# Attention probabilities and values multiplied in fp32 instead of in fp16 high and low halves

## What was changed

Values stay fp32 (one array `V`, one part and the column of ones in 32 columns), ScalarE takes one exponential per unit, and one fp32 matmul multiplies it by the values. The `hi16` and `lo16` arrays, the casts and subtractions, and the splitting of the values go. The probabilities have eight slots instead of four, and `pv` is counted once per four units. The `keep_warm` matmuls inside the two unit loops go; those ahead of the loops stay. The expert products stand whole, once per four units, and not in halves.

```diff
-                def exps(i, first, n):
-
-                    if i >= 4:
-                        act.wait_ge(pv.sem, pv.at(s, first + i - 3))
-                    b = ring[evac.n % 3]
+                def exps(n, g, phase_groups, cols):
+
+                    if g == 0 and n >= 2:
+                        act.wait_ge(pv.sem, pv.at(s, phase_groups + n - 1))
                     act.wait_ge(filled.sem, filled.at(s, evac.n + 1))
-                    ins = nc.scalar.activation(probs[:, i % 4, 0:n], b[:, 0:n], ACT.Exp, bias=lift[:, 0:1], scale=ATT_SCALE)
-                    if first + i in DVE_HIGHS:
-                        evac.inc(ins)
-                    else:
-                        evac.inc(nc.scalar.activation(hi16[:, i % 4, 0:n], b[:, 0:n], ACT.Exp, bias=lift[:, 0:1], scale=ATT_SCALE))
+                    evac.inc(nc.scalar.activation(probs[:, (n % 2) * KVH + g, 0:cols], ring[evac.n % 3][:, 0:cols], ACT.Exp,
+                                                   bias=lift[:, 0:1], scale=ATT_SCALE))
...
-                def low(i, use, slot, n, high=False):
...
-                    if i not in POOL_LOWS:
-                        lows.inc(nc.vector.tensor_tensor(lo16[:, slot, 0:n], probs[:, slot, 0:n], hi16[:, slot, 0:n], ALU.subtract))
...
-                def values_product(i, slot, g, nq, vblk, blk, first, last):
-
-                    if i in POOL_LOWS:
-                        pe.wait_ge(pool_lows.sem, pool_lows.at(s, POOL_LOWS.index(i) + 1))
+                def values_product(n, g, exps_before, nq, vblk, blk, first, last):
+
+                    pe.wait_ge(evac.sem, evac.at(s, exps_before + KVH * n + g + 1))
+                    ins = nc.tensor.matmul(obank[blk % 2][VROWS * g:VROWS * (g + 1), 0:J * nq], V[:, vblk, g, :],
+                                           probs[:, (n % 2) * KVH + g, 0:J * nq], start=first, stop=last)
+                    if g == KVH - 1:
+                        pv.inc(ins)
...
-                    nc.tensor.matmul(dst, V3[:, vblk, g, :], hi16[:, slot, 0:J * nq], start=first, stop=False)
-                    pv.inc(nc.tensor.matmul(dst, V3[:, vblk, g, :], lo16[:, slot, 0:J * nq], start=False, stop=last))
...
-                    for i, (qt, g, kt) in enumerate(U):
-                        if i + 2 < len(U):
-                            scores_g(i + 2)
-                        if i in SECOND_G:
-                            second_half(SECOND_G.index(i) % 2)
-                        if i >= 5 and (qt == 0 or i > ENDS[qt - 1] + 3):
-
-                            keep_warm(1, obank[(qt + 1) % 2])
-                        first = g == 0 and kt == 0
-                        if first and qt >= 2:
+                    for n, (qt, kt) in enumerate(GLOBAL_GROUPS):
+                        if kt == 0 and qt >= 2:
                             pe.wait_ge(oparts_sb.sem, oparts_sb.at(s, qt - 1))
-                        values_product(i, i % 4, g, P, kt, qt, kt == 0, kt == qt)
+                        for g in range(KVH):
+                            if KVH * n + g + 2 < KVH * NG:
+                                scores_g((KVH * n + g + 2) // KVH, ((g + 2) % KVH,))
+                            values_product(n, g, 12, P, kt, qt, kt == 0, kt == qt)
...
+                        if n and ypsum.n < 12:
+                            second()
...
-                        if i in SECOND_L:
-                            second_half(SECOND_L.index(i) % 2)
-                        if i < 4:
-                            keep_warm(2)
...
-                        values_product(len(GLOBAL_UNITS) + i, i % 4, g, nq, b, b, True, True)
+                        for g in range(KVH):
+                            if KVH * b + g + 2 < KVH * NL:
+                                scores_l((KVH * b + g + 2) // KVH, ((g + 2) % KVH,))
+                            values_product(b, g, 12 + KVH * NG + 12, nq, b, b, True, True)
...
+                        for _ in range(SECOND_L[b]):
+                            second()
```

More of the change, by code:

```diff
@@ L41 @@
 W1_SCALE = 64.0
-PARTS = 3
 VROWS = 32
+SLOTS_P = 2 * KVH
 LOCAL = [(0, 96, 0), (96, 96, 64), (192, 96, 160), (288, 96, 256), (384, 96, 352), (480, 32, 384)]
-GLOBAL_UNITS = [(qt, g, kt) for qt in range(T) for g in range(KVH) for kt in range(qt + 1)]
-LOCAL_UNITS = [(b, g) for b in range(len(LOCAL)) for g in range(KVH)]
+GLOBAL_GROUPS = [(qt, kt) for qt in range(T) for kt in range(qt + 1)]
+NG, NL = len(GLOBAL_GROUPS), len(LOCAL)
+GROUPS = NG + NL
 EXPERTS = [[0, 1, E], [2, 3, 4], [5, 6, 7]]
@@ L108, in shape_constants @@
     for g in range(KVH):
-        for part in range(PARTS):
-            m[g, part * VD:(part + 1) * VD, g, :] = np.eye(VD)
+        m[g, 0:VD, g, :] = np.eye(VD)
     put("sum_parts", m.reshape(P, -1))
     return c
[L117 to L130, removed]
+RING_USES = 36 + KVH * GROUPS
+ENDS = [(q + 1) * (q + 2) // 2 - 1 for q in range(T)]
+SECOND_L = [1, 1, 1, 2, 2, 1]
+LN_STEPS, VEC_STEPS, L_STEPS, SETUP_A, SETUP_B = 14, 89, 57, 11, 22
 def program(nc, a, out, seqs=SEQS, dbg=None):
@@ L207, in program @@
         QKT = sb("QKT", [P, J + 1, LEN], F16)
[L208 to L212, removed]
+        V = sb("V", [P, NL, KVH, VROWS])
+        probs = sb("probs", [P, SLOTS_P, LEN])
         hidT = sb("hidT", [P, 3, HC, LEN])
@@ L334, in program @@
         squared = Signal("squared", 4)
-        values = Signal("values", 2)
+        values = Signal("values", 3)
         filled = Signal("filled", RING_USES)
         evac = Signal("evac", RING_USES)
[L338 to L341, removed]
+        pv = Signal("pv", GROUPS)
         oparts_sb = Signal("oparts_sb", T + 6)
@@ L495, in body @@
                     power(s - 1, l_pow_in, l_pow_out, small1[:, 1, :], small1[:, 0, :])
[L496 to L502, removed]
                 if l0:
-                    G = len(GLOBAL_UNITS)
-                    lows_of(0, [i for i in POOL_LOWS if i < G], 12, lambda i: J * P)
                     power(s, pow_in, pow_out, small[:, R2, :], small[:, MS2, :])
-                    lows_of(G, [i for i in POOL_LOWS if i >= G], 12 + G + 12, lambda i: J * LOCAL[LOCAL_UNITS[i][0]][1])
                     norm_powers(s + 1)
@@ L575, in heads_copies, with oparts_copy @@
                         heads.inc(nc.scalar.activation(QKT[:, :, t * P:(t + 1) * P], as16(ring[t % 3]), ACT.Copy))
-                def exps(i, first, n):
-                    if i >= 4:
-                        act.wait_ge(pv.sem, pv.at(s, first + i - 3))
-                    b = ring[evac.n % 3]
+                def exps(n, g, phase_groups, cols):
+                    if g == 0 and n >= 2:
+                        act.wait_ge(pv.sem, pv.at(s, phase_groups + n - 1))
                     act.wait_ge(filled.sem, filled.at(s, evac.n + 1))
-                    ins = nc.scalar.activation(probs[:, i % 4, 0:n], b[:, 0:n], ACT.Exp, bias=lift[:, 0:1], scale=ATT_SCALE)
-                    if first + i in DVE_HIGHS:
-                        evac.inc(ins)
-                    else:
-                        evac.inc(nc.scalar.activation(hi16[:, i % 4, 0:n], b[:, 0:n], ACT.Exp, bias=lift[:, 0:1], scale=ATT_SCALE))
-                def oparts_copy(blk, nq, last_unit):
+                    evac.inc(nc.scalar.activation(probs[:, (n % 2) * KVH + g, 0:cols], ring[evac.n % 3][:, 0:cols], ACT.Exp,
+                                                   bias=lift[:, 0:1], scale=ATT_SCALE))
+                def oparts_copy(blk, nq, groups_done):
                     if oparts_sb.n >= 2:
                         act.wait_ge(osummed.sem, osummed.at(s, oparts_sb.n - 1))
-                    act.wait_ge(pv.sem, pv.at(s, last_unit + 1))
+                    act.wait_ge(pv.sem, pv.at(s, groups_done))
                     oparts_sb.inc(nc.scalar.activation(oparts[:, blk % 2, 0:J * nq], obank[blk % 2][:, 0:J * nq], ACT.Copy))
@@ L615, in body @@
                     heads_copies()
[L616 to L624, removed]
+                    for n, (qt, kt) in enumerate(GLOBAL_GROUPS):
+                        for g in range(KVH):
+                            if n == 0 and g == 1:
+                                act.wait_ge(gate_in.sem, gate_in.at(s, 1))
+                                gate_exp.inc(nc.scalar.activation(gd[:, 1, :], gd[:, 0, :], ACT.Exp))
+                            exps(n, g, 0, J * P)
+                            if g == 1 and n and n - 1 in ENDS:
+                                oparts_copy(ENDS.index(n - 1), P, n)
+                    oparts_copy(T - 1, P, NG)
                     gelus(HC)
@@ L632, in body @@
                     heads_copies()
[L633 to L643, removed]
+                    for b, (q0, nq, k0) in enumerate(LOCAL):
+                        for g in range(KVH):
+                            exps(b, g, NG, J * nq)
+                            if b and g == 1:
+                                oparts_copy(b - 1, LOCAL[b - 1][1], NG + b)
+                            if l1 and (b, g) == (1, 0):
```

(182 more changed lines are left out.)

## The computation

```python
def sdpa(q, k, v, mask):
    scores = jnp.einsum('bhqd,bhkd->bhqk', q, k) / np.sqrt(HD).astype(np.float32)
    scores = jnp.where(mask, scores, jnp.float32(-1e+30))
    probs = jax.nn.softmax(scores, axis=-1)
    return jnp.einsum('bhqk,bhkd->bhqd', probs, v)

def global_latent_attn(x, wq, w_kv_down, w_k_up, w_v_up, wo):
    ...
    causal = i[:, None] >= i[None, :]
    return merge_heads(sdpa(q, k, v, causal)) @ wo

def local_gqa_attn(x, wq, wk, wv, wo):
    ...
    mask = (diff >= 0) & (diff < WIN)
    return merge_heads(sdpa(q, k, v, mask)) @ wo
```

## Where the time went without the edit

| what | value |
|---|---|
| median of three runs | 3307.4 us |
| span of the profiled execution | 3319.2 us |
| TensorE (PE) busy | 2923.7 us, 88% |
| VectorE (DVE) busy | 1803.7 us, 54% |
| ScalarE (ACT) busy | 1785.0 us, 54% |
| GpSimd (POOL) busy | 520.4 us, 16% |
| fp16 value products, L1254 and L1255 | 384.2 and 374.6 us, 1024 records each |
| `keep_warm` matmuls, L1232 | 270.3 us, 752 records |

### Profiler output for the unedited kernel

The page is one execution under the profiler, slowest core; times in us unless marked ns, Lnnn a source line. Parts: engine busy times, 40 slices in busy tenths (PEclk is TensorE's granted clock), DMA queues, the critical chain, the costliest instruction groups (busy, mean ns, idle before and its releaser), DMA issues.

```text
span 3319.2 us, 51507 instructions
## 1 busy us (share of the span) xinstructions
PE 2923.7 (88%) x15254; PEld 1566.4 (47%) x15254; DVE 1803.7 (54%) x5752; ACT 1785.0 (54%) x3065; POOL 520.4 (16%) x518
## 2 busy tenths in 40 slices
PE   4999989898998989999899998989999899998973
PEld 2453544545454454544545444453544545454442
DVE  4455554655556565564655646465555655656552
ACT  3466555555655555565555655555655555655520
POOL 0101020111102111110111102111120111102015
PEclk9899999999899999999899988999999999999986
DMA  4000000000000000000000000000000000000002
GB/s 133 1 4 4 1 11 1 8 4 8 4 1 8 4 8 4 1 11 1 8 4 8 4 1 8 4 8 4 1 11 1 8 4 8 4 1 11 1 7 29
DMA packets 52790, 29.64 MB, mean 9 GB/s; under 512 B 16729, under 2 KB 49378, under 8 KB 52450
## 3 DMA queue, kind: packets, MB, share of 16 engines
q1 hardware_dynamic: 45538, 23.38, 2.6%
q0 software_dynamic: 6912, 2.18, 0.6%
HBM read 16.04 MB, written 10.63 MB: 8 GB/s over the span
## 4 chain that ended last, share of the span: by engine, by line
issue 45%; PE 42%; POOL 6%; DVE 3%; ACT 2%; DMA 1%; SPq 1%; POOLq 0%; ACTq 0%; DVEq 0%
PE bank L1218 9%; PE bank L1254 5%; PE bank L1244 5%; PE bank L1195 4%; POOL lo L502 4%; PE bank L1255 4%; PE bank L1232 3%; PE bank L1263 2%; PE bank L1303 2%; PE bank L1241 1%; PE bank L1278 1%; POOL small L484 1%; PE bank L1332 1%; SPq L416 1%; PE bank L1222 1%
## 5 line engine op out<-in xcount | busy, mean ns | idle before, releaser
L583 ACT ACTIVATE probs<-bank,lift 128x512 f32<-128x512 f32 (+2 forms) x1024 | 651.0, 636 | 561.3 <-PE bank L1244 558.2
L1218 PE MATMUL bank<-w,hidT 128*128 128x128 f32 x4608 | 676.4, 288 | 25.0 <-DVE acc L886 24.2
L1218 PEld LDWEIGHTS bank<-w,hidT 128*128 128x128 f32 x4608 | 571.9, 192 | 147.7 <-issue 102.0
L897 DVE TENSOR_TENSOR lo<-probs,hi 128x512 f16<-128x512 f32 (+2 forms) x768 | 478.1, 622 | 215.0 <-ACT hi L587 197.8
L502 POOL TENSOR_TENSOR lo<-probs,hi 128x512 f16<-128x512 f32 (+2 forms) x256 | 264.7, 1034 | 1742.3 <-ACT hi L587 1742.3
L565 ACT ACTIVATE hidT<-bank,b 128x512 f32<-128x512 f32 x576 | 371.4, 693 | 264.8 <-PE bank L1195 264.4
L587 ACT ACTIVATE hi<-bank,lift 128x512 f16<-128x512 f32 (+2 forms) x752 | 460.8, 613 | 0.0
L1254 PE MATMUL bank<-hi,V 128*32 128x512 f16 (+2 forms) x1024 | 384.2, 375 | 42.3 <-POOL lo L502 25.0
L1244 PE MATMUL bank<-QKT 32*128 32x512 f16 (+2 forms) x1024 | 380.3, 371 | 0.0
L1255 PE MATMUL bank<-lo,V 128*32 128x512 f16 (+2 forms) x1024 | 374.6, 366 | 0.0
L886 DVE SCALAR_TENSOR_TENSOR acc<-bank,cw,acc 128x128 f32<-128x128 f32 x512 | 173.2, 349 | 341.1 <-PE bank L1218 223.4
(11 more groups left out here) (209 smaller groups left out, 3414.3 us busy)
## 6 DMA issues: line engine op xcount, KB each, us to landing
x<-x_dram SPq DMA_DIRECT2D x17, 256.0 KB, 3.1
xn_d<-xn SPq DMA_DIRECT2D x16, 256.0 KB, 2.3
out_dram<-out_sb SPq DMA_DIRECT2D x16, 256.0 KB, 2.4
hidT<-in_L_ffn_w_dram SPq DMA_DIRECT2D x1, 2048.0 KB
slot_d<-entry,slot POOLq DMA_INDIRECT x128
w_a<-in_L_ffn_W_dram SPq DMA_DIRECT2D x1, 1024.0 KB, 9.7
w_b<-in_L_ffn_V_dram SPq DMA_DIRECT2D x1, 1024.0 KB, 8.9
out_dram<-zero_rows_dram SPq DMA_DIRECT2D x1, 1024.0 KB, 10.9
```

The lines of the kernel that those rows point to most:

```text
L583: ins = nc.scalar.activation(probs[:, i % 4, 0:n], b[:, 0:n], ACT.Exp, bias=lift[:, 0:1], scale=ATT_SCALE)
L897: lows.inc(nc.vector.tensor_tensor(lo16[:, slot, 0:n], probs[:, slot, 0:n], hi16[:, slot, 0:n], ALU.subtract))
L1218: ins = nc.tensor.matmul(y, hidT[:, n % 3, c, t * P:(t + 1) * P], w2[:, e, c, :], start=(c == 0), stop=(c == HC - 1 and e != E))
```

## Timing with the edit

Slower: a run takes 3.8% more time than it did.

The changed kernel takes 3436.65 us (median of four, 3432.04 to 3442.6), against 3308.98 us for the kernel before in the same rounds. The ratio is 1.0376 (95% interval 1.0323 to 1.0429): 128 us slower. The forecast was 3475 us with a range of 3400 to 3540.

A forecast was written before the change was run, and what follows sets the result against it. The prediction took TensorE to bound the kernel where the change acts: about 7 us more per sequence in the global stage and 3.5 in the local, 10.5 over 16 sequences or 168 us, giving 3475 us, range 3400 to 3540.

The forecast's parts named there:

- The mechanism: Attention stages: TensorE bounds them; an fp32 product of 512 columns takes about 0.98 us, 0.44 us more than two fp16 halves.
- Work taken from the other engines: Exponential, cast and subtraction removed: worth only what TensorE waited for them, 34.5 us in all, about 2.2 us per sequence.
- The global stage: Per sequence, 17.6 us more for products, against 8.5 us of removed unused matmuls and some 2 us of waits: about 7 more.
- The fp32 products: Global stage: 40 products at 0.44 us more each, 17.6 us more per sequence.
- the 27 unused matmuls: Global stage: removing them at 0.315 us each gives back 8.5 us per sequence.
- the waits: Global stage: TensorE's waits for the other engines go, giving back some 2 us per sequence.
- merging the expert halves moves nothing in sum: Expert products, whole in place of halves: no change in total time.
- The clock stays: TensorE's clock should stay where it is without filler, being packed with real work; losing full clock would only add time.
- The local stage: Per sequence, products 6.6 us more and small ones 0.4; eight removed fillers and last waits return 3 to 4: about 3.5 more.
- those of 384 columns: Local stage: 20 fp32 products cost about 0.33 us more each, 6.6 us per sequence.

## Looking back

### Why the forecast held, and which terms of it missed

**The mechanism: right, and the main cause.** The forecast said that TensorE bounds both attention stages and that an fp32 product of 512 columns takes 0.98 us where two fp16 ones take 0.54. The changed kernel shows 0.98. The experiment isolates it: with each fp32 product replaced by two fp16 matmuls in the same schedule the kernel took 3045 us (one execution) against 3437. So the fp32 products cost 391 us, and they are the cause of the slowdown; everything else in the change together is worth some 260 us of gain, and what remains is the 128 us measured. That else includes a new order of the units: the four groups of a key block now run in turn, where before all key blocks of one group did; no run prices it by itself. A page of the Trainium skill, "FP8 and Floating Point Precision", section TensorE Precision Notes, says that true fp32 takes four passes through the array. The traces agree in the time: fp32 matmuls of 512 columns that follow one another take 0.89 us in the layer 1 projections, against 0.22 us for an fp16 one in the expert layers, about four times as long.

**Work taken from the other engines is worth only what TensorE waited for them: right in the global stage, wrong in the local one.** VectorE lost 609 us of work, ScalarE 369 and GpSimd 265, and TensorE got back some 2.4 us of waits in a global stage. In the local stage the forecast counted the waits as given back as well, but they grew, from 0.4 to 2.2 us per turn.

**The global stage, forecast 7 us more per sequence: the step that was mis-sized.** It measured 0.3 us more in the mean (68.53 against 68.23), and 2.3 more between quick turns, those that run at the full clock throughout. The fp32 products cost 16.2 us where 17.6 was forecast. Against that stand:

- the 27 unused matmuls (8.5 us) and the waits (2.4 us), as forecast;
- "merging the expert halves moves nothing in sum" was wrong: 16 halves set between other matmuls took 10.9 us, with the bias matmuls, and eight whole ones 9.1 us, so merging gave back 1.8 us;
- scores and the small matmuls between the units took 1.1 us less, which the forecast didn't count;
- the kernel before ran some of its global stages at half clock, which a single clean stage doesn't show. The forecast read a stage of 66 us; others took 72 and 77 us, and the mean lies 2.0 us over the quick one.

The last point is seen in two stretches of the kernel before, in the view of stretches (PEclk is the granted clock), one in a quick turn, one in a slow turn:

```profile
1655.00:1670.00 15.00, 15.00 (x36) 4.60 (x35) 5.18 (x11) 5.19 (x8) 1.15 (x1) 0.50 0.00 1
1456.00:1471.00 15.00, 15.00 (x68) 6.04 (x67) 8.57 (x21) 8.82 (x15) 2.89 (x3) 1.00 0.00 1
```

TensorE is busy for all 15 us in both and runs 36 matmuls in one and 68 in the other. The clock fell at the start of the slow stage. This is the timeline of TensorE in the kernel before there, and below it the same two products of a quick turn; until 1643.6 the two turns don't differ:

```profile
1640.73 0.39 PE L1254 MATMUL bank<-hi,V 128*32 128x512 f16 x1 [0.80 <-DVE lo L897]
1643.64 0.61 PE L1254 MATMUL bank<-hi,V 128*32 128x512 f16 x1 [0.74 <-POOL lo L502]
1644.04 0.63 PE L1255 MATMUL bank<-lo,V 128*32 128x512 f16 x1
```

```profile
1441.74 0.39 PE L1254 MATMUL bank<-hi,V 128*32 128x512 f16 x1 [0.80 <-DVE lo L897]
1444.64 0.39 PE L1254 MATMUL bank<-hi,V 128*32 128x512 f16 x1 [0.74 <-POOL lo L502]
```

In both turns TensorE had just waited for the low halves, 0.80 and 0.74 us; in the slow one matmuls of 0.39 us became 0.61, in the quick one they stayed. So these waits alone don't decide it. The changed kernel has no low halves to wait for, and its stage takes 68.5 us in every turn of the trace, at a granted clock of 1.00. That the missing waits are the reason is likely and not shown.

**"The clock stays": wrong in both stages, with opposite signs.** The mean granted clock rose from 0.96 to 1.00 in the global stage, where the forecast gained nothing from it, and fell from 0.95 to 0.92 in the local stage.

**The local stage, forecast 3.5 us more: measured 3.6, by luck.** The products alone fit: those of 384 columns cost 0.33 us more each in a quick turn, as forecast. But quick turns are 2.2 us longer (42.89 against 40.69), and stretches at the low clock add the other 1.4. Waits grew by 1.8 us where they were to shrink; the expert products that stay in the stage or moved behind it took 2.0 us less, by merging. And 1.6 us of work moved out of the stage behind its last product, so like for like it is 5.2 us longer. With unused matmuls put back in both stages the kernel took 3517 us, 149 us more than the changed kernel with its code moved (3368 us): they cost 8.8 us per turn in the global stage and 0.8 in the local one, where they win back part of their time in clock.

**Missing from the forecast: the rest of the turn, 3.8 us longer.** Of this 1.6 us is the work moved here from the local stage. The greater part is waiting: TensorE waits twice at each loop turn instead of once, the second time in the middle of four like transposes, 2.5 to 3.2 us each and 40 us over the run. With 12 unused matmuls put once ahead of the loop, which only moves the later code, that wait vanished and the kernel took 3367.7 us, 69 us less, 47 of them in this part of the turn. So over a third of the measured slowdown of 128 us is the place of the code and not the arithmetic, and over half if all 69 us are counted. The Trainium skill's page "Runtime: NRT & Kernel Launch", section Instruction fetch mechanics, says that a taken branch whose target isn't in the window of code at hand waits for a DMA to fetch it. The traces agree for the wait at the loop's turn: one transfer of the kind "instruction" in queue q8 lies in it, in the kernel before, the changed one and the one with its code moved. The second wait, one transpose further on, has such a transfer of its own; with the code moved the next transfer runs beside the matmuls. The view doesn't name the engine that the queue serves, so that TensorE waits for just this transfer is inferred from the times.

So the forecast lay 38 us over the measured time by two misses of opposite sign: 6.7 us per turn too much for the global stage, and 3.8 too little for the rest of the turn. Its closeness is in part luck. Still open is why the local stage also became 1.1 us per turn shorter, at a higher clock, when only code was moved.

### What to carry to other kernels

Where TensorE is the limit, price a change of number format in its steps from start to start: one fp32 matmul stood for two fp16 ones and cost 0.98 us for their 0.54, and no work freed elsewhere could pay for that. With fp16 products in its place the rest of the change was worth 260 us, so the good half could be had without the bad one: the largest piece of it in a quick global stage was the unused matmuls (8.5 us per turn), then the waits (2.4 us) and the merged expert products (1.8 us). Taken alone from the kernel before, though, the unused matmuls gave next to nothing (3297 and 3301 us in its two short executions), since some stages then ran at half clock and the second wait appeared. And read several turns of a loop before taking one as typical, with the few instructions after the branch: one quick turn hid half-clock stages worth 2 us per turn, and moving code alone was worth 2%. An edit that adds or removes instructions moves code as well, so its price is fair only against a kernel that waits at the same places: the unused matmuls put back cost 80 us by one comparison and 149 by the fair one.

### What the runs showed of the hardware

- The wait at the loop's turn depends on where the code lies. Three kernels (the changed one, that with fp16 products, the one before without unused matmuls) wait 2.4 to 3.2 us more at one and the same transpose; three others (before, the moved code, the unused matmuls put back) do not. In each of the two waits looked at in the changed kernel, one transfer of the kind "instruction" in queue q8 (0.02 MB) is recorded.
- A stage that TensorE enters with waits of 0.7 to 0.8 us sometimes falls to the low clock and sometimes does not. In the kernel before it stayed low though TensorE was then busy without a gap: 15.00 of 15 us at a granted clock of 0.50, with 36 matmuls where the full clock had 68. In the kernel without its unused matmuls the same stage took 59 us at the full level and 91 us at a mean of 0.57.
- An fp32 matmul of 512 columns with only 32 output columns took 0.98 us ahead of a matmul with other weights, where an fp16 one in the same place took 0.31. With 128 output columns two that followed one another took 0.89 us each. Few output columns don't make it cheaper.
